# Straight-line code, and a distance matrix from a ring of twenty columns a node: two transposes, one pass for four graphs

**Trace summary.** One profiled execution on the slowest core, in us unless ns is written; L12 is line 12 of the kernel. 1 busy time (PEld: TensorE's weight loads), 2 busy tenths in 40 slices (PEclk: granted clock), 3 DMA queues, 4 the chain that ended last, 5 costly groups with the idle time before them and its releaser, 6 DMA issues.

```text
span 1182.3 us, 22897 instructions
## 1 busy us (share of the span) xinstructions
PE 1067.9 (90%) x7424; PEld 968.6 (82%) x7424; DVE 956.6 (81%) x3240; ACT 776.0 (66%) x1863; POOL 675.6 (57%) x1020
## 2 busy tenths in 40 slices
PE   1788999999999899998999899998999989999962
PEld 1677988888898788888888789887888978888852
DVE  4457998888888788888988788897888878888763
ACT  2355777677767567776677676775677667767653
POOL 6326655666656466665665565664666556565441
PEclk9989999999999999999999899998999999999986
DMA  6000011011111101111110011110011111100000
GB/s 182 27 19 1 28 37 37 5 33 37 37 37 37 37 9 29 37 37 37 37 37 28 11 37 36 37 37 19 20 37 36 37 38 37 35 2 27 10 10 18
DMA packets 69139, 38.09 MB, mean 32 GB/s; under 512 B 2336, under 2 KB 68384, under 8 KB 69024
## 3 DMA queue, kind: packets, MB, share of 16 engines
q1 hardware_dynamic: 69024, 36.59, 10.7%
HBM read 28.19 MB, written 8.39 MB: 31 GB/s over the span
## 4 chain that ended last, share of the span: by engine, by line
PE 57%; DVE 26%; issue 7%; ACT 5%; POOL 4%; DMA 1%; DVEq 0%; SPq 0%; POOLq 0%
PE banks L1078 14%; PE banks L1080 13%; PE banks L1079 13%; PE banks L1090 5%; PE banks L1084 4%; DVE ST L785 3%; DVE X L822 3%; PE banks L1292 3%; PE banks L1182 2%; PE banks L1293 2%; DVE HLR L938 2%; DVE Q L912 2%; ACT banks L629 2%; DVE MSG L855 2%; DVE banks L1005 2%
## 5 line engine op out<-in xcount | busy, mean ns | idle before, releaser
L1078 PE MATMUL banks<-SH,WHI 128*128 128x256 f32 x576 | 173.6, 301 | 1.2 <-DVE SL L835 1.2
L1080 PE MATMUL banks<-SH,WLO 128*128 128x256 f32 x576 | 166.2, 288 | 0.0
L1079 PE MATMUL banks<-SL,WHI 128*128 128x256 f32 x576 | 165.7, 288 | 0.0
L418 POOL TENSOR_TENSOR VE<-MV,EPS 128x4 f32<-128x4 f32 x96 | 19.3, 201 | 182.5 <-DVE NM L793 182.5
L1078 PEld LDWEIGHTS banks<-SH,WHI 128*128 128x128 f32 x576 | 110.6, 192 | 9.2 <-issue 9.1
L545 ACT ACTIVATE XH<-X,NR,RS 128x128 f32<-128x128 f32 x256 | 105.0, 484 | 14.5 <-POOL NR L422 14.5
L1079 PEld LDWEIGHTS banks<-SL,WHI 128*128 128x128 f32 x576 | 111.0, 193 | 0.0
L1080 PEld LDWEIGHTS banks<-SH,WLO 128*128 128x128 f32 x576 | 110.7, 192 | 0.0
L420 POOL TENSOR_TENSOR RS<-VE,MHALF 128x4 f32<-128x4 f32 x96 | 97.5, 1016 | 7.5
L1084 PE MATMUL banks<-EYE,XH 128*128 128x128 f32 x384 | 61.9, 285 | 39.6 <-ACT XH L545 25.2
L785 DVE BATCH_NORM_STATS2 ST<-X 128x6 f32<-128x128 f32 x384 | 83.5, 280 | 10.5 <-DMA X<-in_x 8.3
(11 more groups left out here) (190 smaller groups left out, 3933.0 us busy)
## 6 DMA issues: line engine op xcount, KB each, us to landing
X<-in_x SPq DMA_DIRECT2D x32, 256.0 KB, 3.8
ADJ<-in_adj SPq DMA_DIRECT2D x32, 256.0 KB, 4.1
ADJT<-in_adjT SPq DMA_DIRECT2D x32, 256.0 KB, 2.9
out<-OUT SPq DMA_DIRECT2D x32, 256.0 KB, 3.1
ROWV<-in_rows SPq DMA_DIRECT2D x1, 513.5 KB, 5.7
X<-in_split_w SPq DMA_DIRECT2D x1, 512.0 KB, 5.9
WSTAGE<-in_split_w SPq DMA_DIRECT2D x1, 512.0 KB, 5.7
X3M<-in_split_w SPq DMA_DIRECT2D x1, 512.0 KB, 6.5
```

What stands on the lines that cost most here:

```text
L1078: mm(o, wh, hi, start=start, stop=False)
L1079: mm(o, wh, lo, start=False, stop=False)
L1080: return mm(o, wl, hi, start=False, stop=stop)
```

**Timings so far.**

- time, median of 3 runs: 1182.71 us (1178.95 to 1183.25)
- the profiled execution: its time, its span: 1184.07 us, 1182.3 us
- TensorE matmul, busy: 1067.9 us (90%), 7424 instructions
- TensorE weight load, busy: 968.6 us (82%)
- VectorE, busy: 956.6 us (81%), 3240 instructions
- ScalarE, busy: 776.0 us (66%), 1863 instructions
- GpSimd, busy: 675.6 us (57%), 1020 instructions
- mean granted TensorE clock, as a share of full speed: 0.973
- one step of 33.49 us (582.45 to 615.94): TensorE, VectorE, ScalarE busy: 32.62, 29.52, 23.97 us
- instruction DMA (two queues): 1.50 MB

**Reference program.**

```python
s = x @ w_se.T + b_se                    # (graphs, 128, 3)
sq = sum(s * s, axis=-1)
dist = sq[:, :, None] + sq[:, None, :] - 2.0 * einsum('bnd,bmd->bnm', s, s)
A = exp(-dist) * mask
msg = relu(x @ w_msg.T + b_msg)
x_nmp = einsum('bnm,bmd->bnd', A, msg)   # goes into a GRU beside a 17-tap convolution of x
```

**Patch.** All five engines' programs are written out for all 36 steps; the loops are gone. Each node has a ring of 32 columns in `RING`, 20 of them in use for each graph's two sides: columns 0 to 15 of a graph are the right side and 4 to 19 the left one. They hold the residual of `s`, its rounded part, ones, and the high and low part of minus half the sum of squares; the factor 2 moves into the scale of `exp`. Two transposes of 128x128 take the places of eight; ScalarE takes the first whole, and the second in four pieces of 32 rows, which stand on the block diagonal of a 128x512 operand that is zero elsewhere. One matmul, 128 rows deep and 512 columns wide, gives the four graphs.

```diff
--- before.py
+++ after.py
@@ -16,7 +16,6 @@
 G = 4
 GROUPS = B // G
 LAGS = 5
-PEELED = 2
 ROUND = 4
 TAPS = 17
 EVEN, ODD = TAPS // 2 + 1, TAPS // 2
@@ -168,8 +167,8 @@
         MSG = sb("MSG", [G, D])
         SS = sb("SS", [G, 3])
         SQ = sb("SQ", [G, 4])
-        SLR = sb("SLR", [G, 2, 4, 4], F32R)
-        LRT = ctx.enter_context(nc.sbuf_tensor("LRT", [16, 2, G, N], F32R))
+        RING = sb("RING", [G * 32 + 4], F32R)
+        LRT = sb("LRT", [G + 1, N], F32R)
         AT = sb("AT", [G, N])
         NMH = sb("NMH", [G, N], F32R)
         NML = sb("NML", [G, N], F32R)
@@ -253,6 +252,14 @@
         def flat(t):
             return t.rearrange("p g n -> p (g n)")
 
+        def ring_ends():
+
+            return RING[:, 0:G * 32].rearrange("p (g e k) -> p g e k", g=G, e=2)[:, :, :, 0:3]
+
+        def ring(first, last, step=1):
+
+            return RING[:, 0:G * 32].rearrange("p (g k) -> p g k", g=G)[:, :, first:last:step]
+
         def mean_half():
 
             return whole("cvM")[:, 0:G * HALF].rearrange("p (g i) -> p g i", g=G)
@@ -283,13 +290,10 @@
         adj_d = adj.rearrange("(s g) n m -> s n g m", g=G)
         out_d = out.rearrange("(s g) n d -> s n g d", g=G)
 
-        def schedule(engine, one_step):
-
-
-            for turn in range(PEELED):
-                for step in range(ROUND):
-                    one_step(turn, step)
-            with engine.Fori(PEELED, GROUPS // ROUND) as turn:
+        def schedule(one_step):
+
+
+            for turn in range(GROUPS // ROUND):
                 for step in range(ROUND):
                     one_step(turn, step)
             for step in range(LAGS - 1):
@@ -341,14 +345,9 @@
                 if d is not None:
                     store(d)
 
-            for turn in range(PEELED):
+            for turn in range(GROUPS // ROUND):
                 for step in range(ROUND):
                     one_step(turn, step)
-            with sp.Fori(PEELED, GROUPS // ROUND - 1) as turn:
-                for step in range(ROUND):
-                    one_step(turn, step)
-            for step in range(ROUND):
-                one_step(GROUPS // ROUND - 1, step)
             for step in range(LAGS - 1):
                 one_step(GROUPS // ROUND, step)
             for s in range(4):
@@ -375,7 +374,9 @@
 
             def constants():
                 small(pp.memset(HLR[:], 1.0))
-                small(pp.memset(SLR[:].bitcast(F32), 1.0))
+                small(pp.memset(RING[:].bitcast(F32), 0.0))
+                small(pp.memset(LRT[:].bitcast(F32), 0.0))
+                small(pp.memset(ring(3, 20, 8).bitcast(F32), 1.0))
                 small(pp.memset(C1[:], 0.0))
                 small(pp.memset(CD[:], 0.0))
                 small(pp.tensor_scalar(row_of("L2_gnn_ln_b"), row_of("L2_gnn_ln_b"), -1.0, None, ALU.add))
@@ -521,7 +522,7 @@
                 if c:
                     dl(c)
 
-            schedule(pool, one_step)
+            schedule(one_step)
 
         @block.scalar
         def _(act):
@@ -602,12 +603,15 @@
 
             def sTe(g):
                 act.wait_ge(pe_sT, g.n + 1)
-                aa(LRT[:].rearrange("p l g n -> p l (g n)"), PS[0:16, BANKS["sT"]:BANKS["sT"] + 2, :], ACT.Copy).then_inc(a_sT, 1)
+                for j in range(G):
+                    rows = slice(32 * j, 32 * j + 32)
+                    aa(LRT[rows, j], bank("sT")[rows, 1], ACT.Copy)
+                aa(LRT[:, G], bank("sT")[:, 0], ACT.Copy).then_inc(a_sT, 1)
 
             def exp(g):
 
                 act.wait_ge(pe_dist, g.n + 1)
-                aa(bank("dist"), bank("dist"), ACT.Exp).then_inc(a_exp, 1)
+                aa(bank("dist"), bank("dist"), ACT.Exp, scale=2.0).then_inc(a_exp, 1)
 
             def nmH(g):
                 act.wait_ge(pe_nmp, g.n + 1)
@@ -748,7 +752,7 @@
                 if b:
                     nmH(b)
 
-            schedule(act, one_step)
+            schedule(one_step)
 
         @block.vector
         def _(dve):
@@ -857,30 +861,23 @@
 
             def s(g):
 
-
-
-                left, right = SLR[:, :, 0].bitcast(F32), SLR[:, :, 1].bitcast(F32)
                 if g.first:
                     dve.wait_ge(consts_ready, 1)
                 dve.wait_ge(pe_msg, g.n + 1)
                 vv.tensor_tensor(SQ[:, :, 0:3], pair_wide("msg", D + 3)[:, :, D:D + 3], row("L1_gnn_b_se"),
                                  ALU.add).then_inc(v_s, 1)
                 dve.wait_ge(v_s, g.n * 5 + 1)
-                vv.tensor_tensor(SS[:], SQ[:, :, 0:3], SQ[:, :, 0:3], ALU.mult).then_inc(v_s, 1)
+                vv.scalar_tensor_tensor(SS[:], SQ[:, :, 0:3], -0.5, SQ[:, :, 0:3], ALU.mult, ALU.mult).then_inc(v_s, 1)
+                vv.tensor_copy(ring(8, 11), SQ[:, :, 0:3]).then_inc(v_s, 1)
                 dve.wait_ge(v_s, g.n * 5 + 2)
-                vv.tensor_reduce(SQ[:, :, 3:4], SS[:], AX_X, ALU.add, negate=True).then_inc(v_s, 1)
+                vv.tensor_reduce(SQ[:, :, 3:4], SS[:], AX_X, ALU.add).then_inc(v_s, 1)
                 dve.wait_ge(v_s, g.n * 5 + 3)
-                vv.tensor_copy(SLR[:, :, 1, 0], SQ[:]).then_inc(v_s, 1)
+                vv.tensor_tensor(ring_ends(), SQ[:, :, 0:3].unsqueeze(2).to_broadcast([128, G, 2, 3]),
+                                 ring(8, 11).bitcast(F32).unsqueeze(2).to_broadcast([128, G, 2, 3]), ALU.subtract)
                 dve.wait_ge(v_s, g.n * 5 + 4)
-                vv.tensor_tensor(SLR[:, :, 1, 1], SQ[:], right[:, :, 0], ALU.subtract).then_inc(v_s, 1)
-                vv.tensor_scalar(SLR[:, :, 0, 0, 0:3], right[:, :, 0, 0:3], 2.0, None, ALU.mult)
-                vv.tensor_scalar(SLR[:, :, 0, 1, 0:3], right[:, :, 0, 0:3], 2.0, None, ALU.mult)
+                vv.tensor_copy(ring(4, 8), SQ[:]).then_inc(v_s, 1)
                 dve.wait_ge(v_s, g.n * 5 + 5)
-                vv.tensor_copy(SLR[:, :, 1, 2:4, 0:3], right[:, :, 0:2, 0:3])
-                vv.tensor_copy(SLR[:, :, 0, 2:4, 3:4], right[:, :, 0:2, 3:4])
-                vv.tensor_scalar(SLR[:, :, 0, 2, 0:3], right[:, :, 1, 0:3], 2.0, None, ALU.mult)
-                vv.tensor_scalar(SLR[:, :, 0, 3, 0:3], right[:, :, 1, 0:3], 2.0, None,
-                                 ALU.mult).then_inc(v_slr, 1)
+                vv.tensor_tensor(ring(12, 16), SQ[:], ring(4, 8).bitcast(F32), ALU.subtract).then_inc(v_slr, 1)
 
             def nmL(g):
                 dve.wait_ge(a_nmH, g.n + 1)
@@ -1066,7 +1063,7 @@
                 if b:
                     nmL(b)
 
-            schedule(dve, one_step)
+            schedule(one_step)
 
         @block.tensor
         def _(pe):
@@ -1177,15 +1174,14 @@
                 pe.wait_ge(v_msgp, g.n + 1)
                 pe.wait_ge(v_slr, g.n + 1)
                 for side in (0, 1):
-                    for j in range(G):
-                        rows_of = SLR[:, j, side].bitcast(F32).rearrange("p b k -> p (b k)")
-                        last = nc.tensor.transpose(PS[0:16, BANKS["sT"] + side, j * N:(j + 1) * N], rows_of, ident)
+                    last = nc.tensor.transpose(bank("sT")[:, side], RING[:, 4 * side:4 * side + N].bitcast(F32), ident)
                 last.then_inc(pe_sT, 1)
 
             def dist(g):
 
                 pe.wait_ge(a_sT, g.n + 1)
-                products("dist", lambda j: LRT[:, 0, j], lambda j: LRT[:, 1, j]).then_inc(pe_dist, 1)
+                mm(whole("dist"), LRT[:, G], LRT[:, 0:G].rearrange("p g n -> p (g n)"), start=True,
+                   stop=True).then_inc(pe_dist, 1)
 
             def nmp(g):
                 pe.wait_ge(a_msg, g.n + 1)
@@ -1389,7 +1385,7 @@
                 if b:
                     gruH(b)
 
-            schedule(pe, one_step)
+            schedule(one_step)
 
 
 def kernel(**inputs):
```

**Predicted.** The prediction took TensorE to bound the steady part, busy for 0.97 of a step. From 1182.7 us it took 23 us for the loop and 20 us for the distance matrix, giving 1140 us, range 1124 to 1158.

**After the run.** Change in run time: -3.6%.

The kernel took 1139.53 us (median of 4 runs, 1138.41 to 1140.01) against 1181.68 us before (4 runs); the ratio is 0.9644, 95% interval 0.9623 to 0.9665. The profiled execution took 1140.01 us, span 1138.2 us.

What follows compares the result with a forecast made beforehand.

Steps and rivals of the forecast that it cites:

- The loop returns: Five returns of the loop in the steady part, about 4.9 us each, 24 us in all; straight-line code recovers 23 us.
- Late code, the strongest way to slower: Straight-line code fetched late, a 3 us stall in each of 32 steps: about 1236 us; chance of slower 0.03.
- The size of the step's gain: Distance matrix in one step: 0.6 to 0.7 us of TensorE's possible 1.1 us count; -20 us over 32 steps.
- ScalarE's eviction: Copy after the distance transposes: four instructions of 128 columns and one of 512, about 1.6 us, now sets the product.
- VectorE's own saving: Distance matrix: VectorE sheds four of eleven small instructions, shortening the 0.19 us wait before the transposes; about 0.3 us.
- The fewer distance transposes: Eight small transposes on TensorE taking 1.03 us become two taking 0.3 us.
- the product: Distance matrix on TensorE: four products in 0.66 us become one of 512 columns, put 0.2 us lower.

**Why the time came out as predicted, and which step was wrong.**

The kernel became 42 us faster for two causes that add up: five loop returns that are gone (23.8 us with the straight-line code alone), and a step of 32.86 instead of 33.49 us, mainly because VectorE's chain through the distance matrix became shorter (20.0 us with the ring of columns alone, the loops kept).

**The loop returns: right.** The forecast took 24 us from the distances of one instruction, 19 steps that cost 24 us more than 19 undisturbed ones, and expected 23 back. With the loops alone written out the kernel took 1158.98 instead of 1182.76 us, and 24 of its steps took 33.49 us each. What a return consists of can be read in the old kernel's trace, around 670 us: the engines stand still on "issue" (they wait for nothing that the profile shows), and TensorE's clock falls behind the gap. Two lines of its timeline and one window (length, busy us of TensorE, its weight loads, VectorE, ScalarE and GpSimd, granted clock, DMA share, GB/s):

```profile
669.68 0.96 DVE L938 TENSOR_TENSOR HLR<-banks,ROWV 128x768 f32<-128x768 f32 x1 [1.72 <-issue]
...
674.98 1.09 PE L1084 MATMUL banks<-EYE,XH 128*128 128x128 f32 x4 [0.95 <-issue]
```

```profile
671.00:679.00 8.00, 7.05 (x21) 5.27 (x22) 4.81 (x16) 2.67 (x5) 2.27 (x2) 0.57 0.02 4
```

VectorE's 1.72 us delays the bias sums that TensorE waits for, TensorE has 0.95 us of its own, and in the 8 us behind it runs at 0.57 of its clock, near the lower of its two levels (1.2 of 2.4 GHz), having stood still for 2.2 us just before. Not every return has the fall: the fourteen microseconds from each of the five returns on have granted clocks of 0.88, 1.00, 0.76, 0.76 and 1.00, and the steps there were 5.5, 3.7, 5.5, 5.6 and 3.7 us too long. So in this kernel a return costs about 3.7 us in stalls and about 1.9 more where the clock falls. Why it fell at three of them no run shows; TensorE had stood still for 2.2 to 2.5 us at all five. Nor is the 1.9 us a fixed price: with the ring in the old loops the clock fell at four of five returns (0.88 over fourteen microseconds), and each return cost 3.6 to 4.1 us. The Trainium skill (Runtime: NRT & Kernel Launch, section Instruction fetch mechanics) says that instructions are fetched ahead in sequence only, and that a taken branch to code outside the current two pages makes the engine wait for a fetch. The trace agrees in kind: waits of 0.9 to 2.0 us on "issue" of VectorE and of TensorE's matmuls are there at the five returns and nowhere in the written-out steps between 200 and 1000 us. That it is a fetch they wait for, no run here shows.

**Late code, the strongest way to slower: did not come.** The forecast feared that written-out code would be fetched late, with a stall of 3 us in every step. In the written-out kernel neither VectorE nor TensorE's matmuls have a wait on "issue" between 200 and 1000 us.

**The size of the step's gain: right, 0.6 to 0.7 us forecast, 0.63 measured. Its reason: wrong, so the size came out right by luck.** The forecast held that TensorE bounds the step, as it is busy for 0.97 of it, and that of the 1.1 us that TensorE would save only 0.5 us ahead of the distances' product and 0.2 in it count, because ScalarE's eviction (its copy of the transposed columns), priced at 1.6 us, comes late and now sets the product. This is the step that failed. First, the eviction was mis-sized: it consists of five instructions of 128 columns, not of four and one of 512, and took 1.37 us. Second, and more important, it sets nothing: with its four block pieces left out the kernel took 1140.05 us instead of 1139.53 (0.9654 of the kernel before, against 0.9644). Third, what TensorE saved is not what was gained. Its busy time in a step fell by 1.37 us ((782.99 - 750.15) / 24, over 24 steps with the old distances in straight-line code and 24 after), and its waits on VectorE rose from 0.87 to 1.61 us; six transposes added to the new kernel, 0.66 us of work, changed nothing (1138.81 us). VectorE's own saving, about 0.3 us by the forecast, entered its sum at most as a shorter wait of TensorE.

What set the step instead is VectorE, helped by GpSimd. Four small VectorE instructions put into the new kernel cost 0.31 us a step, 1149.43 us in all. The 0.63 us can be read from two places of VectorE's timeline. The first is the way from the first instruction of the distances to the low parts behind them, in the old kernel and in the new one:

```profile
580.85 0.16 DVE L866 TENSOR_TENSOR SQ<-banks,ROWV 128x12 f32<-128x12 f32 x1
...
582.21 0.45 DVE L834 TENSOR_TENSOR SL<-C,SH 128x288 fp32r<-128x288 f32 x1
```

```profile
562.23 0.16 DVE L867 TENSOR_TENSOR SQ<-banks,ROWV 128x12 f32<-128x12 f32 x1
...
563.13 0.45 DVE L838 TENSOR_TENSOR SL<-C,SH 128x288 fp32r<-128x288 f32 x1
```

1.36 us became 0.90: 0.46 us, where the forecast had about 0.3. The dependent steps did not become fewer: in both kernels four waits of one instruction for the one before take 0.81 us (580.85 to 581.66, 562.23 to 563.04). What is gone are the six independent instructions that stood behind them, 0.08 us each; the two that the new kernel has beside its dependent ones fall into the waits and cost nothing. So six count, where the forecast took the net four.

The rest is at the third layer's low parts, `H2L`, first with the old distances in straight-line code, then in the new kernel:

```profile
584.31 0.59 ACT L641 ACTIVATE H2H<-banks 128x512 fp32r<-128x512 f32 x1
...
584.79 0.13 DVE L784 SCALAR_TENSOR_TENSOR NM<-ST,NM 128x4 f32<-128x4 f32 x1
...
585.01 0.69 DVE L837 TENSOR_TENSOR H2L<-banks,H2H 128x512 fp32r<-128x512 f32 x1
```

```profile
574.88 0.59 ACT L654 ACTIVATE H2H<-banks 128x512 fp32r<-128x512 f32 x1
...
575.90 0.13 DVE L797 SCALAR_TENSOR_TENSOR NM<-ST,NM 128x4 f32<-128x4 f32 x1
575.95 0.68 DVE L850 TENSOR_TENSOR H2L<-banks,H2H 128x512 fp32r<-128x512 f32 x1
```

0.22 us became 0.05. With the old distances VectorE came to it just too early (in the old kernel it stood still there for 0.15 us) for ScalarE's high part `H2H`, which follows TensorE's transposes for that layer and ended at 584.90 us, 0.11 us ahead of its reader; in the new kernel it ended 0.48 us ahead (575.47), because TensorE comes earlier. So 0.17 us is what counts of TensorE's saving, and 0.46 + 0.17 = 0.63. The fewer distance transposes are not what it takes: with six put back, the gap stayed at 0.05 us and `H2H` ended 0.47 us ahead. What else became shorter on TensorE's way there is the product: from the GRU's four transposes ahead of it to the first matmul behind it took 1.11 us with the old distances and 0.67 in the new kernel, 0.44 less, where the forecast had 0.2. That the 0.17 us comes from the product is read from the traces; no run tried it by itself.

The lesson of the miss is in the old trace: TensorE was busy for 0.97 of a step and its chain went through matmuls, yet VectorE's way from the GRU's gate to the bias sums was equally long, 0.15 us short of it. A saving on the busier engine was worth that little, until the other chain took over.

**What to carry to other kernels.**

Where two engines' chains are nearly as long as each other, price a change on both, and take the longer of the two chains that are left; a wait of 0.1 to 0.2 us at the place where they meet is the sign. On the chain of this kernel an instruction of 8 to 24 elements counted 0.08 us when independent and 0.20 when it waited for the one before, and nothing when it fell into such a wait; taking some out was worth more than taking transposes out of an engine that was busy for 97% of a step. A hardware loop over a long body should be priced from the distance of one instruction from step to step: the steps with a return stand out at once.

**What was not expected of the hardware.**

A loop return cost 3.7 to 5.6 us of the whole pipeline, though neither VectorE nor TensorE's matmuls stood still on "issue" for more than 2.0 us at a time: their stalls come one behind the other, and in three of five returns TensorE then ran for some microseconds at a lower granted clock. And 36 steps written out read fewer instruction bytes from memory (1.41 MB with the old distances) than the same steps with six rounds in a loop (1.50 MB), so the loop did not spare the fetching.
